# A gated cross-attention and mixture layer: the second batch's attention moved between the layer's tiles, over one shared context buffer

## The diff under test

The layer's tile 0 now follows the attention of the first four tiles. The attention of tile t+3 comes after layer tile t, for t = 1 to 4, and its queries are turned inside that tile. `ctxq` holds one batch; the second batch's context is loaded after the weights, and rounded by ScalarE alone once the first batch's attention is done. The second group of weights arrives in the places of `xs` that the second batch's rows take later. The eight PSUM banks are divided anew: the layer has one set of three instead of two, the attention of later tiles two, the turned queries one. The loops are written out; `xn`, `bias` and `hw` have buffers of their own; GpSimd neither rounds nor quantises; the row term is made per tile by ScalarE.

```diff
-        ctxq = sb("ctxq", [P, B, KC, D], FP16)
+        ctxq = sb("ctxq", [P, KC, D], FP16)
+    ROUNDED = {"V": [(0, 0), (0, 3), (0, 5), (0, 7)],
+               "S": [(0, 1), (0, 2), (0, 4), (0, 6)] + [(1, k) for k in range(KC)]}
+    LOWERED = {"V": W1 + [LB, W3[3]], "G": W2 + W3[:3]}
-        acc = [[pb(f"acc{s}{n}", [P, HALF], FP32) for n in range(G)] for s in range(2)]
+        lbank = [bank["f"], bank["s"], bank["t"]]
+        def attn_bank(t, n):
+            early = {(0, 0): "a0", (0, 1): "a1", (1, 0): "f", (1, 1): "s",
+                     (2, 0): "t", (2, 1): "a0", (3, 0): "a1", (3, 1): "s"}
+            return bank[early.get((t, n), f"a{n}")]
...
# GpSimd, from the constants on
+            for t in range(TPB):
+                q_scales(t)
+            rsqrt2(0)
+            pool.wait_ge(xn_ready, 1)
+            for item in W2:
+                low_part(item)
+            rsqrt2(1)
+            for item in W3[:3]:
+                low_part(item)
+            rsqrt2(2)
+            add_bias(0)
+            q_scales(4)
...
# VectorE, from the last chunk of the first batch to layer tile 1
+            round_ctx(0, 7)
+            add_attention(0)
+            norm_moments(0)
+            add_attention(1)
+            normalise(0)
+            low_part(W1[0])
+            xT_low(0)
+            for item in W1[1:]:
+                low_part(item)
+            add_attention(2)
+            add_attention(3)
+            norm_moments(1)
+            route(0)
+            low_part(LB)
+            hwT_low(0)
+            normalise(1)
+            add_layer(0, SECOND)
+            add_layer(0, FIRST)
+            xT_low(1)
+            low_part(W3[3])
+            scale_bias()
+            norm_moments(2)
+            add_layer(0, THIRD)
+            normalise(2)
             tile_moments(4)
+            route(1)
+            quantise(4)
+            hwT_low(1)
...
# TensorE
+            def layer_tile(t):
+                pe.wait_ge(xT_lo_done, NH * (t + 1))
+                if t == 0:
+                    pe.wait_ge(attn_added, 3)
+                else:
+                    pe.wait_ge(layer_added, G * (t - 1) + 2)
+                layer(t, FIRST, range(KC)).then_inc(first_done, 1)
+                if t == 0:
+                    pe.wait_ge(attn_added, NH * TPB)
+                layer(t, SECOND, range(KC - 2))
+                pe.wait_ge(hw_ready, t + 1)
+                pe.matmul(hwT_psum, hw[:, :], ident32[:, :], is_transpose=True, start=False, stop=True,
+                          skip_group_check=True).then_inc(hw_turned, 1)
+                layer(t, SECOND, range(KC - 2, KC))
+                pe.wait_ge(hwT_lo_done, t + 1)
+                if t == 0:
+                    low_ready(pe, LB)
+                experts(SECOND)
+                experts(FIRST)
+                if t + 1 < TILES:
+                    turn_x(t + 1)
+                if 1 <= t <= 4:
+                    turn_q(t + 3)
+                if t >= 1:
+                    pe.wait_ge(layer_added, G * t)
+                layer(t, THIRD, range(KC))
+                experts(THIRD)
...
+            for k in range(3, KC):
                 sum_columns(k)
+                attend_chunk(0, k)
+                attend_chunk(1, k)
+                if k == 4:
+                    turn_q(2)
+                if k == 6:
+                    turn_q(3)
+            attend_half(2, 0)
+            attend_half(2, 1)
+            attend_half(3, 0)
+            turn_x(0)
+            attend_half(3, 1)
+            for t in range(TILES):
+                layer_tile(t)
+                if 1 <= t <= 4:
+                    for n in range(NH):
+                        attend_half(t + 3, n)
+                if t == 1:
                     sum_last_batch()
```

More of the change, by code:

```diff
@@ L51, in flamingo_layer @@
     R = ER // E
+    assert B == 2 and TPB == 4 and KC == 8 and NH == 2
     WIDE = 400
@@ L74, in flamingo_layer @@
     KP = KC // 2
[L75 to L86, removed]
+    LB = ("lb", 0)
+    W1, W2, W3 = ([(g, kp) for kp in range(KP)] for g in range(G))
+    ring_items = [("ctx", 0, k) for k in range(KC)]
+    ring_items += [("w", *i) for i in W1] + [("w", *W3[0]), ("w", *W3[1]), ("w", *W3[2]), ("lb", 0, 0), ("w", *W3[3])]
+    ring_items += [("ctx", 1, k) for k in range(KC)]
+    ROUNDED = {"V": [(0, 0), (0, 3), (0, 5), (0, 7)],
+               "S": [(0, 1), (0, 2), (0, 4), (0, 6)] + [(1, k) for k in range(KC)]}
+    LOWERED = {"V": W1 + [LB, W3[3]], "G": W2 + W3[:3]}
+    RAISED = W1 + W2 + [W3[0], LB] + W3[1:]
+    ZEROED_BY_V = 3
     with ExitStack() as stack:
@@ L155, in flamingo_layer, with q_bank @@
         b_router = sc[:, N_SCALARS:N_SCALARS + E]
-        INV1, INV2, ZS1, C, D1, D2, CD1, CD2, NKZ1, SS, C0 = (cc[:, i:i + 1] for i in range(11))
+        INV1, INV2, ZS1, C, D1, NZ1, CD1, CD2, SS, C0, NZ2 = (cc[:, i:i + 1] for i in range(11))
         TX, TF = th[:, 0:1], th[:, 1:2]
-        acc = [[pb(f"acc{s}{n}", [P, HALF], FP32) for n in range(G)] for s in range(2)]
[L161 to L167, removed]
+        ctx_low = ctxq[:, :, :].bitcast(UINT8).rearrange("p k (n two) -> p k n two", two=2)
+        q_low = q_16[:, :, :].bitcast(UINT8).rearrange("p i (n two) -> p i n two", two=2)
+        bank = {name: stack.enter_context(nc.psum_tensor(f"bank_{name}", [P, HALF], FP32))
+                for name in ("f", "s", "t", "x0", "x1", "a0", "a1", "q")}
+        xbank = [bank["x0"], bank["x1"]]
+        lbank = [bank["f"], bank["s"], bank["t"]]
+        h_psum, lg_psum = bank["f"][:, 0:ER], bank["f"][:, ER:ARW]
+        hwT_psum = bank["f"][:, HWT_AT:HWT_AT + P]
+        def attn_bank(t, n):
+            early = {(0, 0): "a0", (0, 1): "a1", (1, 0): "f", (1, 1): "s",
+                     (2, 0): "t", (2, 1): "a0", (3, 0): "a1", (3, 1): "s"}
+            return bank[early.get((t, n), f"a{n}")]
+        def q_bank(t):
+            return bank["t" if t == 1 else "q"][:, :].bitcast(FP16).rearrange("p (k c) -> p k c", c=P)
         small_in = sem("small_in")
+        bias_in = sem("bias_in")
         x0_first_half = sem("x0_first_half")
@@ L173, in flamingo_layer @@
         ring_in = [sem(f"ring_in{s}") for s in range(RING)]
+        w2_in = [sem(f"w2_in{kp}") for kp in range(KP)]
         tanh_ready = sem("tanh_ready")
@@ L189, in flamingo_layer @@
         attn_half = sem("attn_half")
-        added = sem("added")
-        chunks_added = [sem("chunks_added_0"), sem("chunks_added_1")]
+        attn_added = sem("attn_added")
+        sums_added = [sem("sums_added_0"), sem("sums_added_1")]
         colsum_done = sem("colsum_done")
@@ L213, in flamingo_layer @@
         layer_part = sem("layer_part")
+        layer_added = sem("layer_added")
         stored = sem("stored")
         block = stack.enter_context(nc.Block())
[L218 to L246, removed]
@@ L267, in ctx_is_zeroed, with ctx_is_rounded @@
[L267 to L288, removed]
+        def ctx_is_rounded(eng, b, k):
+            by = "V" if (b, k) in ROUNDED["V"] else "S"
+            eng.wait_ge(ctx_rounded[by], ROUNDED[by].index((b, k)) + 1)
@@ new lines, in ctx_is_zeroed, with low_ready, high_ready, ring_at @@
+        def ctx_is_zeroed(eng, k):
+            by = "V" if k < ZEROED_BY_V else "G"
+            eng.wait_ge(ctx_zeroed[by], k + 1 if by == "V" else k - ZEROED_BY_V + 1)
+        def low_ready(eng, item):
+            by = "V" if item in LOWERED["V"] else "G"
+            eng.wait_ge(w_lo_done[by], LOWERED[by].index(item) + 1)
+        def high_ready(eng, item):
+            eng.wait_ge(w_hi_done, RAISED.index(item) + 1)
+        def ring_at(entry):
+            i = ring_items.index(entry)
+            return i % RING, i // RING
@@ new lines, in ring_ready, with weights_ready, raw_part @@
+        def ring_ready(eng, entry):
+            slot, turn = ring_at(entry)
+            eng.wait_ge(ring_in[slot], 16 * (turn + 1))
+        def weights_ready(eng, item):
+            if item in W2:
+                eng.wait_ge(w2_in[item[1]], 16)
+            else:
+                ring_ready(eng, ("lb", 0, 0) if item == LB else ("w", *item))
+        def raw_part(item):
+            if item == LB:
+                return ring[:, ring_at(("lb", 0, 0))[0], :]
+            g, kp = item
+            width = CUTS[g + 1] - CUTS[g]
+            slot = xs[:, TPB + kp, :] if item in W2 else ring[:, ring_at(("w", *item))[0], :]
+            return slot[:, 0:2 * width].rearrange("p (k c) -> p k c", c=width)
@@ L329, in _ @@
-            (c1, _), (c2, _), (c3, _) = (group_cols(g) for g in range(G))
[L330 to L334, removed]
+            load_x(1)
+            load_ctx(0, 0)
+            load_ctx(0, 1)
+            load_x(2)
+            load_ctx(0, 2)
@@ new lines, in _ @@
+            load_x(3)
+            load_ctx(0, 3)
+            load_ctx(0, 4)
+            for k in range(RING, KC):
+                ctx_is_rounded(sp, 0, k - RING)
+                load_ctx(0, k)
+            for kp in range(KP):
```

(278 more changed lines are left out.)

431 lines of the change are left out of this document (129 added, 302 removed).

## What the kernel has to compute

```python
# x: (2, 512, 1024) f32, ctx: (2, 1024, 1024) f32
def fake_quant(x, s, z):
    return (clip(round(x / s + z), 0, 255) - z) * s
def xattn(x1, x2):                       # per batch: (512 x 1024) @ (1024 x 1024)
    return matmul(fake_quant(x1, ...), fake_quant(x2, ...))
def ffn(x):
    base = x @ W_base.T + b_base         # 1024 x 1024
    weights = sparsemax(x @ W_router.T + b_router)     # 8 experts
    h = einsum('bsd,edr->bser', x, lora_A)             # rank 16: 128 columns
    return base + einsum('bser,bse,ero->bso', h, weights, lora_B)
x = x + tanh(g_xattn) * xattn(layernorm(x), ctx)
x = x + tanh(g_ffn) * ffn(layernorm(x))
```

## The kernel as it stood

| | before |
|---|---|
| time, median of 3 runs | 192.6 us |
| the profiled execution: its own time / span | 191.74 us / 190.0 us |
| TensorE matmul busy | 164.2 us (86%) |
| VectorE / ScalarE / GpSimd busy | 115.2 / 54.2 / 74.8 us |
| mean granted clock of TensorE | 0.98 |
| HBM read / written | 18.39 / 4.19 MB |

### Profiler output for the unedited kernel

One profiled execution on the slowest core, in us unless ns is written; L12 is line 12 of the kernel. 1 busy time (PEld: TensorE's weight loads), 2 busy tenths in 40 slices (PEclk: granted clock), 3 DMA queues, 4 the chain that ended last, 5 costly groups with the idle time before them and its releaser, 6 DMA issues.

```text
span 190.0 us, 2716 instructions
## 1 busy us (share of the span) xinstructions
PE 164.2 (86%) x932; PEld 141.4 (74%) x932; DVE 115.2 (61%) x227; ACT 54.2 (29%) x78; POOL 74.8 (39%) x106
## 2 busy tenths in 40 slices
PE   0066999894899729997999999999999999999993
PEld 0032455443348729995999999999999999999992
DVE  4666639978977999598912852762562581341321
ACT  3058589999734114002200200200200020020000
POOL 8777456894994967004150150050032024000000
PEclk9999999998899988999999999999999999999999
DMA  5999998866486500110110020011011011011011
GB/s 146 365 408 414 372 396 339 288 187 252 118 245 186 169 0 0 71 43 0 58 52 0 5 85 25 3 67 43 0 67 43 0 67 43 0 67 47 0 67 43
DMA packets 9610, 22.72 MB, mean 120 GB/s; under 512 B 1024, under 2 KB 5120, under 8 KB 9600
## 3 DMA queue, kind: packets, MB, share of 16 engines
q1 hardware_dynamic: 9600, 22.59, 33.5%
HBM read 18.39 MB, written 4.19 MB: 119 GB/s over the span
## 4 chain that ended last, share of the span: by engine, by line
PE 65%; DVE 17%; POOL 7%; issue 3%; DMA 3%; ACT 2%; SPq 1%; POOLq 0%; ACTq 0%
PE acc L857 47%; PE acc L790 7%; PE acc L865 6%; PE xbank L844 3%; DMA xs<-in_x 3%; DVE w_lo L660 2%; DVE cum L682 2%; POOL q L395 2%; DVE sums L245 2%; POOL rs L371 2%; DVE ctxq L653 2%; DVE stats L597 1%; DVE cand L684 1%; DVE xs L627 1%; PE xbank L797 1%
## 5 line engine op out<-in xcount | busy, mean ns | idle before, releaser
L857 PE MATMUL acc<-w_hi,xT_lo 128*128 128x400 f32 (+1 forms) x192 | 66.8, 348 | 0.0
L857 PE MATMUL acc<-w_hi,xT_hi 128*128 128x400 f32 (+1 forms) x192 | 65.6, 341 | 0.0
L857 PE MATMUL acc<-w_lo,xT_hi 128*128 128x400 f32 (+1 forms) x192 | 65.4, 341 | 0.0
L857 PEld LDWEIGHTS acc<-w_hi,xT_lo 128*128 128x128 f32 x192 | 36.4, 189 | 0.4
L857 PEld LDWEIGHTS acc<-w_lo,xT_hi 128*128 128x128 f32 x192 | 36.4, 189 | 0.0
L857 PEld LDWEIGHTS acc<-w_hi,xT_hi 128*128 128x128 f32 x192 | 36.3, 189 | 0.0
L790 PE MATMUL acc<-ctxq,qT 128*128 128x512 f16 x128 | 30.9, 389 | 2.6 <-ACT qT L471 1.7
L410 POOL TENSOR_TENSOR xs<-xs,ctxq 128x1024 f32 (+1 forms) x8 | 19.7, 2467 | 23.3 <-DVE ctxq L653 20.9
L507 ACT ACTIVATE hwT_hi<-acc 128x128 fp32r<-128x128 f32 x8 | 2.2, 278 | 91.7 <-PE acc L927 91.7
L790 PEld LDWEIGHTS acc<-ctxq,qT 128*128 128x128 f16 x128 | 12.3, 100 | 17.7 <-ACT qT L471 3.8
L707 DVE SCALAR_TENSOR_TENSOR xs<-acc,th,xs 128x400 f32<-128x400 f32 (+3 forms) x24 | 13.0, 568 | 19.3 <-PE acc L865 18.6
(11 more groups left out here) (75 smaller groups left out, 203.7 us busy)
## 6 DMA issues: line engine op xcount, KB each, us to landing
ring<-in_ctx SPq DMA_DIRECT2D x16, 512.0 KB, 7.3
xs<-in_x SPq DMA_DIRECT2D x7, 512.0 KB, 7.3
ring<-in_weights SPq DMA_DIRECT2D x8, 400.0 KB, 3.2
out_y<-xs SPq DMA_DIRECT2D x8, 312.0 KB, 2.2
out_y<-xs SPq DMA_DIRECT2D x8, 200.0 KB, 1.9
ring<-in_weights SPq DMA_DIRECT2D x4, 360.0 KB, 3.6
xs<-in_x SPq DMA_DIRECT2D x2, 256.0 KB, 3.1
ctxq<-in_b_base SPq DMA_DIRECT2D x1, 512.0 KB, 5.4
```

Source lines behind the costliest of these rows:

```text
L857: ins = pe.matmul(acc[i][g][:, 0:CUTS[g + 1] - CUTS[g]], l, r[:, k, cols], start=(k == 0 and a == 0), stop=(k == KC - 1 and a == 2))
```

## Expected

TensorE was taken to bound the running layer at 15.15 us a tile. Tile 0 ending near 59 (start 38 plus 21) against a break-even of 63 gains 4 us: 188.5 us, range 181.5 to 196.

## Measured

The edit cost 4.0% of the run time.

| | before | after |
|---|---|---|
| time, median of 4 runs each | 192.84 us | 200.35 us |
| ratio, 95% interval | | 1.0403 [1.0359, 1.0446] |
| the profiled execution: its own time / span | 191.74 / 190.0 us | 200.56 / 198.8 us |
| TensorE matmul busy | 164.2 us | 167.4 us |
| VectorE / ScalarE / GpSimd busy | 115.2 / 54.2 / 74.8 us | 127.0 / 57.8 / 59.5 us |

What follows compares the result with a forecast made beforehand.

Steps and rivals of the forecast that it cites:

- the deferred attention costs about 16.5 us: Second batch's 64 attention matmuls (14.2 us), with turned queries and column sums, add about 16.5 us after layer tile 0.
- The break-even: Layer tile 0 must end at 63 (79.5 - 16.5) for no change; it was expected near 59, gaining 4 us.
- The layer starts near 38: First batch's attention done near 28, then a serial VectorE chain of about 10 us before the layer.
- Tile 0 takes the 21 us of before: Layer tile 0, with VectorE's work in one order and GpSimd sharing, given 21 us as before, ending near 59.
- the two low parts that the prediction priced at 4.01 us: Before layer tile 0's end in the kernel before, two low parts VectorE owed took 4.01 us.
- single banks and the vector work between the tiles cost nothing net: Between layer tiles, single layer banks and extra vector work mostly hide under longer tiles; taken as costing nothing net.
- The way to the other side: GpSimd's third-group low parts await VectorE's moments; tile 0 ends at 66, tile 1 stalls 3 us more: 198 us.

## Looking back

### Why the prediction was wrong

**The main cause, outright.** Putting the layer ahead of the second batch's attention took from TensorE the work that it had while VectorE and GpSimd prepared the layer, and left it waiting for VectorE, which GpSimd held up. GpSimd makes low parts there (what is left of a weight beside its rounded, high part). In the changed kernel the layer's first two tiles take 45.61 us, 38.84 before; with GpSimd's low parts left out they take 37.79 us, so 7.8 us of them come from VectorE being held up by GpSimd. The same edit saves 4.0 us there in the kernel before. The second loss is ahead of the layer: its first stage, in the order and division of before, starts the layer 2.65 us sooner, and matmuls at the lower of TensorE's two levels took a further 3.2 us in the profiled execution, for a reason that stays open. In the spans these three come to 13.7 us (198.8 to 185.1), where GpSimd's low parts cost the kernel before 5.5 (190.0 to 184.5). So the change puts 16.0 us of attention behind tile 1 and starts the layer 13.95 us sooner, but the first two tiles take 6.8 us longer, and the span grows by 8.8. With the former first stage and without GpSimd's low parts the changed kernel takes 187.11 us (0.9689 of before), the kernel before without those low parts 187.92 us (0.9733). That is 0.4% apart, with intervals that overlap: that the interleaving by itself gains anything is not shown, and by the outer ends of the intervals it is at most about 1.4%.

**That no matmul is removed, and that the deferred attention costs about 16.5 us: right.** It is 15.98 us (109.23 against 93.25 us behind tile 1), and in the steady part nothing is lost: 19.10 us a tile with attention, 15.14 without.

**The break-even: the right question, answered wrongly.** The prediction reasoned that the change breaks even if the layer's tile 0 ends at 63 us, and added up 59: a start near 38, and 21 us for the tile. Tile 0 ended at 70.76. Both terms of that sum were too small, by 6.0 and 5.8 us, and together they are nearly all of the distance from the 188.5 us predicted to the 200.35 measured.

- *The layer starts near 38.* It started at 43.96. The estimate took the first batch's attention to be done near 28; its first add began at 33.84. VectorE stood idle for 7.91 us before it, while ScalarE alternated between rounding, turned queries and row sums, and TensorE's matmuls went at the lower level until 25.9 us. With the former order and the upper level (and GpSimd's low parts left out, which come later) the start was 38.14, as predicted; the mistake was to take the new first stage to be as quick as the old one. That the clock would rise later than in the kernel before, where the matmuls were at the upper level from 18.4 us on, could not be read from the trace of before.
- *Tile 0 takes the 21 us of before.* It took 26.8. The prediction named the low parts, adds, moments, routing and normalisation that VectorE does in one order, but priced them by the total of a tile before, when part of this work ran beside the second batch's attention. Beside GpSimd's low parts VectorE's three took 7.60 us instead of 2.54, a routing step on 128x8 elements 1.94 instead of 0.23, the low part of the expert weights 2.67 instead of 1.22, the normalisation 2.18 instead of 0.81. Together that is 9.6 us on the chain that TensorE waited for. The sign stood in the trace of before: a routing step on 128x8 elements took 2.25 us there beside a bias add of GpSimd, and 0.17 in tile 0 of the changed kernel, where nothing as wide ran beside it; and the two low parts that the prediction priced at 4.01 us ran beside GpSimd too.

**That single banks and the vector work between the tiles cost nothing net: right from tile 2 on, wrong for tile 1.** Tile 1 took 18.8 us, 17.3 before, where a bare tile with turned queries is 15.6 (15.14 + 0.45); the normalisation of tile 2 and the quantising of tile 4 took 2.87 and 2.85 us beside GpSimd's bias adds, and these stay when the low parts are left out.

**The way to the other side.** The prediction named a slower outcome too, 198 us: GpSimd's low parts waiting for VectorE's moments, and the routing holding tile 0 to 66 us. That the time was near is luck, for the mechanism was another: none of TensorE's nine longest waits is for a GpSimd result. It waited for VectorE, and VectorE was held up by GpSimd. With all low parts on VectorE, no work left out, the kernel took 197.99 us, less than the 200.35 of the change, although VectorE had seven more to make.

**How GpSimd holds VectorE up.** Three low parts of 0.85 us became 2.53 us each beside GpSimd's of 2.35, and an operation of 0.23 us on 8 columns became 1.94. The Trainium skill, "SBUF — State Buffer", section "SBUF: two separate sides", says of the port pair that VectorE and GpSimd have in common: "The shared pair is an **exclusive lock**, not a bandwidth split"; for VectorE operations with two inputs in SBUF or in a two-port mode, the engine that starts first holds it for a whole instruction, and the other waits. The trace agrees for the low parts, which have two inputs in SBUF (0.85 us to 2.53); of the operation on 8 columns no row shows the mode. The two low parts of the turned x, which have one input in PSUM, took 1.29 us beside GpSimd's low parts and 1.29 without them.

### What to carry to other kernels

Moving a block of TensorE work later also moves away what it covered: before pricing such a change, list what the other engines do during that block, and ask what TensorE will wait for in its place. Price operations of VectorE by the rows in which GpSimd runs beside them, and not by the mean; giving GpSimd a share of element-wise work can cost VectorE more than the share (7.60 us for three low parts beside it, 6.23 us for seven alone). A new order of the start-up stage is a change of its own, and is worth running by itself.

### What was not expected of the hardware

The same first stage ran at two speeds, in the changed kernel and in the one without GpSimd's low parts. With the matmuls of 512 columns 0.43 us apart until 25.9 us the layer started at 43.96, with 0.22 us from 18.7 us on at 40.78. The granted clock of both profiles reads 1.00 there, so the spacing has to be read from the rows. Ninety-six matmuls ahead of the first real one didn't hold the upper level over a gap of 2.73 us: the granted clock of the next 10 us was 0.61.
